# Groups of one tile, eight to a lot, with block and bank tables in 16 bits and one lot behind a block's last group

**Profile.** How to read it: one execution, slowest core, us unless ns; L and a number is a source line. 1 busy time by engine, 2 the same in 40 slices (tenths; PEclk the granted TensorE clock), 3 DMA queues, 4 the chain that set the end, 5 groups by cost and what they waited for, 6 DMA issues and landing times.

```text
span 2962.4 us, 40040 instructions
## 1 busy us (share of the span) xinstructions
PE 2122.5 (72%) x10624; PEld 1440.8 (49%) x10625; DVE 1874.9 (63%) x4274; ACT 857.5 (29%) x1458; POOL 2055.8 (69%) x2150
## 2 busy tenths in 40 slices
PE   0003883577778797886978778887778787787977
PEld 0002552455645555565554555555545555455553
DVE  8997552565755747567575675756656757557473
ACT  8301441132222223322232322323223223322222
POOL 0047776777777777777777777777777777777760
PEclk6556997698989888998989889898889998898887
DMA  6001221544444444444444444444444444444471
GB/s 198 0 4 29 78 71 52 133 107 123 104 107 127 108 129 106 115 120 106 129 105 114 120 108 129 106 115 119 108 108 127 108 130 106 107 128 106 130 87 18
DMA packets 271786, 305.49 MB, mean 103 GB/s; under 512 B 164504, under 2 KB 211118, under 8 KB 271342
## 3 DMA queue, kind: packets, MB, share of 16 engines
q0 software_dynamic: 98016, 251.62, 32.8%
q1 hardware_dynamic: 140104, 18.08, 4.1%
q10 hardware_dynamic: 33480, 33.36, 3.5%
HBM read 276.27 MB, written 26.62 MB: 102 GB/s over the span
## 4 chain that ended last, share of the span: by engine, by line
POOL 31%; PE 25%; issue 13%; DVE 9%; DMA 2%; ACT 2%; ACTq 1%; POOLq 0%; DVEq 0%; SPq 0%; another core or an unknown queue 0%
POOL gathered L993 31%; PE sum_banks L1067 9%; PE f_banks L1086 7%; DVE gathered L1505 2%; DMA gathered<-table,col 1%; PE turned L1037 1%; PE f_banks L1205 1%; DVE onehot L1478 1%; PE f_banks L1109 1%; DVE stats L1618 1%; PE f_banks L1206 1%; PE f_banks L1108 1%; ACTq L847 1%; PE scores L1050 1%; PE f_banks L1111 1%
## 5 line engine op out<-in xcount | busy, mean ns | idle before, releaser
L993 POOL DMA_INDIRECT gathered<-table,col x1872 | 1801.5, 962 | 572.6 <-issue 567.3
L1067 PE MATMUL sum_banks<-gathered,onehot 128*128 128x260 f32 x3744 | 1059.0, 432 | 0.0
L1067 PEld LDWEIGHTS sum_banks<-gathered,onehot 128*128 128x128 f32 x3744 | 756.5, 213 | 149.3 <-issue 13.7
L1505 DVE TENSOR_TENSOR gathered<-gathered,scores 128x512 f32<-128x512 f32 x940 | 582.8, 681 | 8.1
L1487 DVE TENSOR_REDUCE scored<-scores 128x64 f32<-128x192 f32 x235 | 83.7, 356 | 602.9 <-PE scores L1050 485.6
L1246 ACT COPY onehot_t<-turned 128x1024 bf16<-128x1024 bf16 x236 | 238.8, 1012 | 644.7 <-PE turned L1037 635.2
L292 POOL DMA_INDIRECT edge_list<-payload,pos x244 | 236.7, 970 | 248.4 <-DVE pos L436 171.0
L1050 PE MATMUL scores<-t,onehot_t 128*128 x1880 | 121.5, 179 | 272.4 <-DVE gathered L1505 207.0
L1478 DVE TENSOR_TENSOR onehot<-scores,col 128x1024 f32<-128x1024 f32 x236 | 287.7, 1219 | 1.0
L1050 PEld LDWEIGHTS scores<-t,onehot_t 128*128 128x128 bf16 x1880 | 97.2, 99 | 376.4 <-issue 368.6
L1250 ACT ACTIVATE gathered<-e 128x32 f32<-128x32 f32 x235 | 54.0, 230 | 633.6 <-DVE e L1493 633.4
(11 more groups left out here) (327 smaller groups left out, 2507.0 us busy)
## 6 DMA issues: line engine op xcount, KB each, us to landing
gathered<-table,col POOLq DMA_INDIRECT x1880
xn_batch<-xn ACTq DMA_DIRECT2D x13, 512.0 KB, 4.4
x_all<-in_x SPq DMA_DIRECT2D x1, 6144.0 KB
x_batch<-in_x ACTq DMA_DIRECT2D x12, 512.0 KB
out<-xf ACTq DMA_DIRECT2D x12, 512.0 KB
edge_list<-xn_all SPq DMA_DIRECT2D x2, 2176.0 KB, 14.0
edge_list<-payload,pos POOLq DMA_INDIRECT x244
col<-edge_list SPq DMA_DIRECT2D x236, 8.0 KB, 2.4
```

What stands on the lines that cost most here:

```text
L993: g.indirect_dma_start(gathered[:, l, t, :], None, sh["table"], bass.IndirectOffsetOnAxis(ap=col[l][:, t // G, t % G, 0:1], axis=0)).then_ ...
L1067: last = t.matmul(sum_banks[:, ds(banks_of[g], 1), 0:TB].rearrange("p a w -> p (a w)"), onehot[:, l % 3, g * G + k, :], gathered[:, l, g * ...
L1505: v.tensor_tensor(value, value, wgt_psum[:, tiles, :].unsqueeze(3).broadcast_to([P, G, H, HD]), ALU.mult).then_inc(s_mul, 1)
```

**Timings so far.**

| | us |
|---|---|
| median of 3 (lowest to highest) | 2958.03 (2954.34 to 2962.71) |
| the profiled execution | 2964.27, span 2962.4 |
| TensorE busy | 2122.5 (72%) |
| GpSimd busy | 2055.8 (69%) |
| VectorE busy | 1874.9 (63%) |
| ScalarE busy | 857.5 (29%) |
| chain that ended last | POOL 31%, PE 25%, issue 13%, DVE 9% |

**Computes.**

```python
def _L0_gnn_ref(h, edge_index, W, b, a_src, a_dst):
    N, IN_DIM, OUT_DIM, HEADS, E = (6250, 256, 256, 4, 100000)
    idx_i, idx_j = (edge_index[0], edge_index[1])
    Wh = (h @ W.T + b).reshape(N, HEADS, HEAD_DIM)
    ...
    e = jax.nn.leaky_relu(alpha_src[idx_i] + alpha_dst[idx_j], NEG_SLOPE)
    m = jax.ops.segment_max(e, idx_i, num_segments=N)
    ex = jnp.exp(e - m[idx_i])
    denom = jax.ops.segment_sum(ex, idx_i, num_segments=N)
    att = ex / denom[idx_i]
    out = jax.ops.segment_sum(att[:, :, None] * Wh[idx_j], idx_i, num_segments=N)
    return out.reshape(N, OUT_DIM)
...
xn = _layernorm(x, axis=-1)
x = x + _L0_gnn_ref(xn, edge_index, ...) + _L0_mix_ref(xn[None], ...)[0]
x = x + _L0_ffn_ref(_layernorm(x, axis=-1)[None], ...)[0]
```

**Modification.** The list's groups become one tile of 128 edges instead of two, eight to a lot instead of four, so a lot stays eight tiles. TensorE thus reads eight block numbers and nine bank numbers a lot. VectorE's products (L1505) stay four a lot of two tiles each, now by a constant of their own, and the transposes inside the sums stay ahead of the last two tiles. The tables of block and bank numbers are kept in 16 bits instead of 32. A block counts as finished one lot behind its last group instead of two (in groups: 8 instead of 8, with eight groups a lot). The sweep that runs once ahead of the loop works on a group, so on one tile.

```diff
--- before.py
+++ after.py
@@ -45,9 +45,10 @@
 EARLY = TE // CHUNK * CHUNK
 DEAD = 63
 FLIGHT = 16
-G = 2
+G = 1
 GR = G * P
-GROUPS = 4
+GROUPS = 8
+PRODUCTS = 4
 LOTS = 6
 
 
@@ -148,14 +149,14 @@
         grp_end = sb("grp_end", [P, NBK])
         grp_no = sb("grp_no", [P, BLK_COLS])
         grp_blk = sb("grp_blk", [P, BLK_COLS])
-        grp_blk_i = sb("grp_blk_i", [P, BLK_COLS], I32)
+        grp_blk_i = sb("grp_blk_i", [P, BLK_COLS], U16)
         seq = sb("seq", [P, BLK_COLS])
         bank_i = sb("bank_i", [P, BLK_COLS], I32)
         first_seq = sb("first_seq", [P, LOT_COLS])
         lot_no = sb("lot_no", [P, LOT_COLS])
         lot_ge = keys[0][:, 0:LOT_COLS * (NB - 1)].rearrange("p (r b) -> p r b", b=NB - 1)
         lot_f = sb("lot_f", [P, LOT_COLS, LOT_WORDS])
-        lot_i = sb("lot_i", [P, LOT_COLS, LOT_WORDS], I32)
+        lot_i = sb("lot_i", [P, LOT_COLS, LOT_WORDS], U16)
         grp_due = sb("grp_due", [P, NBK])
         it_cmp = keys[0][:, 0:ITERS * IT_MAX].rearrange("p (k i) -> p k i", i=IT_MAX)
         it_end = sb("it_end", [P, ITERS + 1])
@@ -473,7 +474,7 @@
             step(v.tensor_tensor(done_block, done_block, first_seq[:, :], ALU.add))
             v.tensor_copy(lot_i[:, :, :], lot_f[:, :, :]).then_inc(s_blk, 1)
 
-            step(v.tensor_scalar(grp_due[:, 0:NB], grp_end[:, 0:NB], float(2 * GROUPS), None, ALU.add))
+            step(v.tensor_scalar(grp_due[:, 0:NB], grp_end[:, 0:NB], float(GROUPS), None, ALU.add))
             for k in range(ITERS):
                 last_block = BATCH * k - 1 if k else NB - 1
                 last = v.tensor_scalar(it_cmp[:, k, :], iota_row[:, 0:IT_MAX], float(LOTS * GROUPS),
@@ -1061,7 +1062,7 @@
                 pe.wait_ge(s_cp, n + 1)
                 zero(ds(banks_of[GROUPS], 1))
                 for g in range(GROUPS):
-                    if g == GROUPS - 1:
+                    if g == GROUPS - 2:
                         transposes(*after(it, l, 2))
                     for k in range(G):
                         last = t.matmul(sum_banks[:, ds(banks_of[g], 1), 0:TB].rearrange("p a w -> p (a w)"),
@@ -1074,7 +1075,7 @@
                 blocks = blocks_of(number(*after(it, l, 1)))
                 banks_of = words_of(mybir.EngineType.PE, lots[0:1, ds(n, 1), 0:GROUPS + 1]
                                     .rearrange("a l w -> a (l w)"), 1)
-                pe.wait_ge(s_mul, n * GROUPS + GROUPS)
+                pe.wait_ge(s_mul, n * PRODUCTS + PRODUCTS)
                 by_node(*after(it, l, 1), blocks)
                 piece(2 * l)
                 sums(it, l, banks_of)
@@ -1495,14 +1496,14 @@
             def products(it, l):
                 dve.wait_ge(s_p, number(it, l) + 1)
                 step(v.tensor_copy(wgt_psum, gathered[:, l, :, C:TB]))
-                for g in range(GROUPS):
+                for g in range(PRODUCTS):
                     product(it, l, g)
 
             def product(it, l, g):
 
-                tiles = slice(g * G, g * G + G)
+                tiles = slice(g * TILES // PRODUCTS, (g + 1) * TILES // PRODUCTS)
                 value = gathered[:, l, tiles, 0:C].rearrange("p k (a d) -> p k a d", d=HD)
-                v.tensor_tensor(value, value, wgt_psum[:, tiles, :].unsqueeze(3).broadcast_to([P, G, H, HD]),
+                v.tensor_tensor(value, value, wgt_psum[:, tiles, :].unsqueeze(3).broadcast_to([P, TILES // PRODUCTS, H, HD]),
                                 ALU.mult).then_inc(s_mul, 1)
 
             def lot(it, l, piece):
@@ -1704,16 +1705,16 @@
             "ad": sb("ad", [P, NBP, H]),
             "wT": sb("wT_mix", [P, 2, 3 * C]), "kv_bd": sb("kv_bd", [P, 2, KVC]), "ln": sb("ln", [P, 4, C]),
             "b1_col": sb("b1_col", [P, 2]), "b2_row": sb("b2_row", [1, C]),
-            "blk": sb("blk", [1, NG], I32),
-            "lots": sb("lots", [1, NG // GROUPS, LOT_WORDS], I32),
+            "blk": sb("blk", [1, NG], U16),
+            "lots": sb("lots", [1, NG // GROUPS, LOT_WORDS], U16),
             "bounds": sb("bounds", [1, ITERS + 1], I32),
             "table": nc.dram_tensor("table", (NBP * P + 1, TB), F32, kind="Internal").ap(),
             "xn": nc.dram_tensor("xn", (NBP * P, C), F32, kind="Internal").ap(),
-            "lot_dram": nc.dram_tensor("lot_dram", (P * LOT_COLS * LOT_WORDS,), I32, kind="Internal").ap(),
+            "lot_dram": nc.dram_tensor("lot_dram", (P * LOT_COLS * LOT_WORDS,), U16, kind="Internal").ap(),
             "edge_scores": nc.dram_tensor("edge_scores", (LIST, H), F32, kind="Internal").ap(),
             "list": edge_list[0:LIST * 2].rearrange("(e w) -> e w", w=2),
             "windows": edge_list.rearrange("(q e) -> q e", e=2 * Q),
-            "blk_dram": nc.dram_tensor("blk_dram", (P * BLK_COLS,), I32, kind="Internal").ap(),
+            "blk_dram": nc.dram_tensor("blk_dram", (P * BLK_COLS,), U16, kind="Internal").ap(),
             "RMAX": bass.bass_isa.ReduceOp.max,
         }
         stage_sort_and_mix(nc, A, sh)
```

**Estimate beforehand.** The prediction took GpSimd's gathers in the lot loop to bound the kernel. Its sum was 2958.0 - 60.9 (one iteration less) - 5 (loop end) + 1 (register reads) = 2893 us, range 2880 to 2912.

**Outcome.** Slower: a run takes 10.1% more time than it did.

The changed kernel took 3259.78 us (median of 4, 3243.33 to 3273.83) against 2959.16 us of before: ratio 1.1015, 95% interval 1.0984 to 1.1046, some 300 us slower.

A forecast was written before the change was run, and what follows sets the result against it.

The forecast's parts named there:

- What set the pace before: Lot loop: GpSimd's gathers set the pace, 1.268 us each, 10.1 us for a lot of eight.
- What one iteration less is worth: Lot loop: 38 iterations instead of 39, so 48 gathers fewer, -60.9 us.
- The end of the loop: Behind the last gather: with two or three padding lots instead of about five, some 5 us less.
- How much room TensorE had: TensorE in the loop: busy 80%, 3.4 lots behind where six are allowed; extra work under about 2 us a lot stays hidden.
- What the reads cost: TensorE's eight more register reads a lot: off the path, perhaps 1 us at the end.
- The path to slower: TensorE's sequencer: reads and bank switches cost over 2.5 us a lot, pace 10.6 us a lot, about 3000 us; chance 0.04.

**Why the prediction was wrong.**

It forecast 2893 us, and 3259.8 us was measured. The main cause: TensorE reads 17 instead of 9 numbers into registers in every lot, and each is 16 bits wide. With the tables in 32 bits and all else of the change kept (both kernels with the tables cut to 45 iterations, so that the wider ones fit), the kernel took 2984.5 us (1.0071 of before) where the one with 16 bits took 3243.8 us (1.0948): the width is worth 259 us. With 4 + 5 numbers read and one address for two tiles, as before, the changed kernel took 2905.8 us, so reads and addresses together cost 354 us, against 54 us that the change would otherwise have won. That variant gives many tiles another tile's block or bank, and serves for its time alone. Neither the width nor the number does it alone: in the kernel before, 16-bit tables gave 1.0031, eight more 32-bit numbers 1.0011, both together 1.0716.

**What set the pace before.** The prediction read GpSimd's gathers as the pace, 1.268 us each and 10.1 us a lot, from idle time that was nearly all issue. That held: in the variant with reads and addresses back at their old number, the first gather started at 507.69 us and the last at 2821.95 us, 2314.3 us for 228 lots or 10.15 us each.

**What one iteration less is worth.** The prediction had 39 iterations going to 38 and 48 gathers fewer, 60.9 us. 1824 gathers were counted, and in that same variant the stretch from first to last gather fell from 2375.5 us (504.62 to 2880.12) to 2314.3 us, by 61.2 us. The step was right.

**The end of the loop.** Five us less were expected because fewer lots of padding stand at the end. In that variant the span went on for 84.7 us behind the last gather (2906.6 - 2821.95), against 82.3 us before. This gain did not come. The prediction took it that padding lots kept the last rows waiting, and that two or three fewer would bring them sooner; but the last wait for rows ended 28.7 us behind the last gather (2850.66 - 2821.95), against 20.2 us before. The loop also began 3 us later in the profiled execution (other kernels with groups of one tile began it at 504.7 to 506.7 us, so this is mostly scatter). Together the variant gained 54 us and not 65.

**How much room TensorE had.** This step failed first. The prediction took TensorE's busy share of 80% and a backlog of 3.4 lots where six are allowed, and concluded that up to about 2 us more a lot would stay off the path. It does not hold even for a third of that: from the variant above, eight more address programs alone lengthened a lot that waits for nothing else from 5.94 to 6.59 us, and the kernel from 2905.8 to 2974.6 us. In the kernel before with 16-bit tables and eight more unused numbers such lots took 7.8 us, 2.1 us more than before, and the kernel lost 7%. The busy share counts matmuls only, not the time in which TensorE's sequencer works or the handshakes with VectorE and ScalarE; and room in a buffer bridges a burst, but says nothing of whether the backlog is worked off before the next. A better estimate is how long the consumers stood idle for lack of gathered rows, in the view of waits of the kernel before:

```profile
DVE scored L1487 <- DMA gathered<-table,col: 113.2, 38, 9.7
```

113.2 us over 234 lots is 0.48 us a lot. With the tables in 16 bits alone it fell to 65.3 us while the time rose by 9 us; in the variant above it was 24.8 us, and with the eight address programs more, 0.8 us. In the changed kernel this wait is gone altogether, and GpSimd waits for TensorE for 382.5 us instead. It is an estimate and no exact measure: part of the time was lost before it was used up.

**What the reads cost.** This is the term of the sum that was mis-sized. The prediction counted eight more reads and priced them at nothing on the path and 1 us at the end; it did not look at the 16 bits at all, nor at the address that each tile now needs. A lot that waits for nothing else went from 5.75 us to between 8.4 and 9.0 us. In the kernel before with 16-bit tables such lots took 6.0 us, and with eight more numbers read as well, 7.8 us: (7.82 - 6.00) / 8 = 0.23 us for each further 16-bit number. The Trainium skill, Runtime: NRT & Kernel Launch, Instruction fetch mechanics, states about 200 ns per register for register loads (from HBM, by the page's Terms); the 16-bit reads of this case, from SBUF, come near that. The 0.23 us is the price of a further number, not of its width alone. Eight more 32-bit numbers in the kernel before left such lots at 5.74 us, but there TensorE waits for VectorE's products anyway, which can hide them. With groups of one tile, the shortest such lots between 1320 and 1980 us took 7.09 us with 32 bits and 8.39 us with 16: 1.3 us, or 0.08 us for each of 17 numbers.

**What the addresses cost.** One address for two tiles instead of one for each took 139 us off the changed kernel (3120.6 us), and 69 us where the reads were already back at 4 + 5 numbers (2974.6 to 2905.8 us). The two causes share a sequencer, so their parts don't add up to one number.

**The path to slower.** The prediction did name it, a sequencer that takes over 2.5 us more a lot and then sets the pace, but at 10.6 us a lot, 3000 us, and a chance of 0.04. Measured were (3182.86 - 505.90) / 228 = 11.74 us a lot: 1.59 us over the gathers' 10.15, or 362 us, less the 61 us of the iteration saved. The granted clock goes with it: behind a gap of 3.06 us it was 0.51, and twelve sums took 5.30 instead of 2.90 us. As a lot with slow and one with fast sums took nearly the same time, 9.01 and 8.55 us, it seems to be the sequencer's work and not the clock that bounds these lots; how the time would be with the clock at full speed throughout was not tried.

**What to carry to other kernels.**

Numbers that an engine reads into registers in an inner loop are work of its sequencer, which no busy share shows: look for "issue" ahead of the first instruction that uses them, and keep such tables 32 bits wide where they fit (259 us here). A cost that hides behind a wait shows nothing when tried alone; two of them, at 0.3% and 0.1% alone, cost 7% together here, so try them together too. Before adding work to the engine that isn't the pace, estimate its room by the time for which its side waits for the pacing engine (113 us here), not by its idle share (20%).

**What the hardware showed that I had not expected.**

- Reading a number of 16 bits from SBUF into a TensorE register cost 0.23 us at the margin, while eight more of 32 bits in one load left the lots at 5.74 us, behind a wait for VectorE that may hide them. Why width matters was not tried. What a 32-bit number costs when nothing hides it is open too: with one-tile groups, 17 of them and 20 register programs, lots that wait for nothing else took 7.1 to 7.5 us.
- For 16-bit numbers it made no difference how they were split between the two tables: 8 + 9 numbers, and 12 + 5, nine of them used in either case, gave shortest lots of 7.81 and 7.82 us. So numbers that nothing uses cost as well.
- Where TensorE stood waiting ahead of the eight small score matmuls, a register program ahead of each one instead of each second one stretched them from 0.58 to 1.06 us, about 0.12 us for each of four more programs.
